# A cross-attention and quantised FFN kernel: output projections packed from eight products to six, moved by a tile, and the last reciprocals by halves

## What was changed

`wvo` and `attn` become 128 rows high, with free axes of 2 groups and 4 places (head h is group h // 4, place h % 4). Rows 0 to 95 of a place hold one head, as before. The three 32-row blocks of the fourth head of each group are copied to rows 96 to 127 of the first three places. `project` and `project_late` then contract 128 rows in six products in place of eight over 96.

For `attn`, the single scaling product at tile 6 becomes, for batches 0 to 5, one over three heads of each group and three of 32 rows that write to rows 96 to 127. For `wvo`, ScalarE makes the three copies in batch 2, before the exponentials of tiles 1, 2 and 5. Batches 6 and 7 and `project_last` stay with 96 rows and eight products.

`project` moves from tile 8 to tile 9, `residual` with it (tiles 10, 11, and its last two steps at tile 0 of the next batch), and `weights_vo` with its copies on ScalarE from tile 9 to tile 11 of batch 1. In `normalise_last`, one reciprocal of 14 columns, which waited for both transposed halves of the sums, becomes two of 7, each of which waits for its own half alone (both still stand behind both transposes); the copies of the result on ScalarE and GpSimd become two each, and the transposes back wait for their own half.

```diff
+PACKED = [(g, j) for g in range(2) for j in range(3)]
-        wvo = sb("wvo", [C, 2, HP, D])
+        wvo = sb("wvo", [128, 2, 4, D])
-        attn = sb("attn", [C, H, 2, S])
-        attn_late = sb("attn_late", [C, H, 2, S])
+        attn = sb("attn", [128, 2, 4, 2, S])
+        attn_late = sb("attn_late", [128, 2, 4, 2, S])
...
-            pool.wait_ge(s.inverted, 1)
-            pool.tensor_copy(inv_t[64:C, :], inv_t[0:32, :]).then_inc(s.inv_third, 1)
-            pool.wait_ge(s.inv_third, 1)
+            for k in range(2):
+                blocks = slice(k * (HQ // 64), (k + 1) * (HQ // 64))
+                pool.wait_ge(s.inverted, k + 1)
+                pool.tensor_copy(inv_t[64:C, blocks], inv_t[0:32, blocks]).then_inc(s.inv_third, 1)
+                pool.wait_ge(s.inv_third, k + 1)
...
+                if b == 2 and t in (1, 2, 5):
+                    j = t // 2
+                    act.activation(wvo[C:128, :, j, :], wvo[32 * j:32 * j + 32, :, 3, :], ACT.Copy).then_inc(s.wvo_copied, 1)
...
-                    if b == 1 and t == 9:
+                    if b == 1 and t == 11:
                         act.wait_ge(s.wvo_made, 1)
...
-                    dve.tensor_tensor(pair[:, :, par, :], p_o[par][0:C, 0:HQ].rearrange("p (h i) -> p h i", i=S),
-                                      inv[:, :].rearrange("p (h i) -> p h i", i=S), ALU.mult)\
-                        .then_inc(s.attn_made, 1)
+                    heads = p_o[par][0:C, 0:HQ].rearrange("p (g j i) -> p g j i", j=4, i=S)
+                    factors = inv[:, :].rearrange("p (g j i) -> p g j i", j=4, i=S)
+                    if b < B - 2:
+                        last = dve.tensor_tensor(pair[0:C, :, 0:3, par, :], heads[:, :, 0:3, :], factors[:, :, 0:3, :], ALU.mult)
+                        for j in range(3):
+                            rows = slice(32 * j, 32 * j + 32)
+                            last = dve.tensor_tensor(pair[C:128, :, j, par, :], heads[rows, :, 3, :], factors[rows, :, 3, :],
+                                                     ALU.mult)
+                    else:
+                        last = dve.tensor_tensor(pair[0:C, :, :, par, :], heads, factors, ALU.mult)
+                    last.then_inc(s.attn_made, 1)
...
-                def invert():
-                    for k in range(2):
-                        dve.wait_ge(step[k], 1)
-                    dve.reciprocal(inv_t[0:32, :], den_t[:, :].rearrange("p (k j) -> p k j", j=32)[:, :, 0]).then_inc(s.inverted, 1)
+                def invert(k, cols, blocks, heads):
+                    dve.wait_ge(step[k], 1)
+                    dve.reciprocal(inv_t[0:32, blocks], den_t[:, cols].rearrange("p (k j) -> p k j", j=32)[:, :, 0])\
+                        .then_inc(s.inverted, 1)
...
-                    if b in (2, 4) and t >= T - 3:
-                        for step in ((0,), (1,), (2, 3))[t - (T - 3)]:
-                            residual((b - 2) // 2, step)
+                    if b in (2, 4) and t >= T - 2:
+                        residual((b - 2) // 2, t - (T - 2))
+                    if b in (3, 5) and t == 0:
+                        residual((b - 3) // 2, 2)
+                        residual((b - 3) // 2, 3)
...
             def project(p):
                 pe.wait_ge(s.attn_made, 2 * p + 2)
-                for h in range(H):
-                    last = pe.matmul(p_o[1][0:TOK, 0:D], attn[:, h, :, :].rearrange("c b i -> c (b i)"), wvo[:, h % 2, h // 2, :],
-                                     start=(h == 0), stop=(h == H - 1))
+                if p == 0:
+                    pe.wait_ge(s.wvo_copied, 5)
+                for n, (g, j) in enumerate(PACKED):
+                    last = pe.matmul(p_o[1][0:TOK, 0:D], attn[:, g, j, :, :].rearrange("c b i -> c (b i)"), wvo[:, g, j, :],
+                                     start=(n == 0), stop=(n == 5))
...
-                if b in (2, 4) and t == 8:
+                if b in (2, 4) and t == 9:
                     project((b - 2) // 2)
...
-                if b == 1 and t == 9:
+                if b == 1 and t == 11:
                     weights_vo()
```

More of the change, by code:

```diff
@@ L524, in _ @@
                 else:
-                    if b == 1 and t == 9:
+                    if b == 1 and t == 11:
                         act.wait_ge(s.wvo_made, 1)
                         for par, bank in enumerate((p_o[0], p_x)):
-                            act.activation(wvo[:, par, :, :], bank[0:C, 0:HP * D].rearrange("p (j c) -> p j c", c=D), ACT.Copy)\
-                                .then_inc(s.wvo_copied, 1)
+                            act.activation(wvo[0:C, :, par::2, :], bank[0:C, 0:HP * D].rearrange("p (g j c) -> p g j c", g=2, c=D),
+                                           ACT.Copy).then_inc(s.wvo_copied, 1)
                     if n == LO_DVE[0]:
@@ L533, in _ @@
                         act.wait_ge(s.lo_dve_made, lo_before(n, LO_DVE))
-                    if n == T + 9:
+                    if n == T + 11:
                         act.wait_ge(s.wvo_copied, 2)
@@ L548, in _ @@
                     .then_inc(s.sig_spread, 1)
-            act.wait_ge(s.inverted, 1)
-            act.activation(inv_t[32:64, :], inv_t[0:32, :], ACT.Copy).then_inc(s.inv_second, 1)
+            for k in range(2):
+                blocks = slice(k * (HQ // 64), (k + 1) * (HQ // 64))
+                act.wait_ge(s.inverted, k + 1)
+                act.activation(inv_t[32:64, blocks], inv_t[0:32, blocks], ACT.Copy).then_inc(s.inv_second, 1)
             act.wait_ge(s.late_projected, 1)
@@ L705, in columns @@
                     dve.transpose(den_t[:, cols], p_o[1][C:128, cols]).then_inc(step[k], 1)
-                def invert():
-                    for k in range(2):
-                        dve.wait_ge(step[k], 1)
-                    dve.reciprocal(inv_t[0:32, :], den_t[:, :].rearrange("p (k j) -> p k j", j=32)[:, :, 0]).then_inc(s.inverted, 1)
+                def invert(k, cols, blocks, heads):
+                    dve.wait_ge(step[k], 1)
+                    dve.reciprocal(inv_t[0:32, blocks], den_t[:, cols].rearrange("p (k j) -> p k j", j=32)[:, :, 0])\
+                        .then_inc(s.inverted, 1)
                 def rows(k, cols, blocks, heads):
-                    dve.wait_ge(s.inverted, 1)
-                    dve.wait_ge(s.inv_second, 1)
-                    dve.wait_ge(s.inv_third, 1)
+                    dve.wait_ge(s.inverted, k + 1)
+                    dve.wait_ge(s.inv_second, k + 1)
+                    dve.wait_ge(s.inv_third, k + 1)
                     dve.transpose(inv[:, cols], inv_t[:, blocks].unsqueeze(2).to_broadcast([C, n_blocks, 32]))\
@@ L720, in scale @@
                     cols = slice(first * S, (first + n_heads) * S)
-                    dve.tensor_tensor(attn[:, first:first + n_heads, 1, :],
+                    dve.tensor_tensor(attn[0:C, first // 4, first % 4:first % 4 + n_heads, 1, :],
                                       p_o[1][0:C, cols].rearrange("p (h i) -> p h i", i=S),
@@ L728, in normalise_last @@
                 columns(*halves[1])
-                invert()
+                invert(*halves[0])
+                invert(*halves[1])
                 rows(*halves[0])
@@ L1046, in project_late @@
                 pe.matmul(p_o[0][0:TOK, 0:D], ident[0:TOK, 0:TOK], xb[:, p, :], start=True, stop=False)
-                for h in range(H):
-                    last = pe.matmul(p_o[0][0:TOK, 0:D], attn_late[:, h, :, :].rearrange("c b i -> c (b i)"),
-                                     wvo[:, h % 2, h // 2, :], start=False, stop=(h == H - 1))
+                for n, (g, j) in enumerate(PACKED):
+                    last = pe.matmul(p_o[0][0:TOK, 0:D], attn_late[:, g, j, :, :].rearrange("c b i -> c (b i)"),
+                                     wvo[:, g, j, :], start=False, stop=(n == 5))
                 last.then_inc(s.late_projected, 1)
@@ L1058, in project_last @@
                     pe.wait_ge(s.last_attn_made, min(1 + h // 2, 3))
-                    last = pe.matmul(p_x[0:TOK, 0:D], attn[:, h, :, :].rearrange("c b i -> c (b i)"), wvo[:, h % 2, h // 2, :],
-                                     start=False, stop=(h == H - 1))
+                    last = pe.matmul(p_x[0:TOK, 0:D], attn[0:C, h // 4, h % 4, :, :].rearrange("c b i -> c (b i)"),
+                                     wvo[0:C, h // 4, h % 4, :], start=False, stop=(h == H - 1))
                 last.then_inc(s.projected, 1)
@@ L1066, in weights_vo @@
                 pe.wait_ge(s.attn_made, 1)
-                pe.wait_ge(s.lo_dve_made, lo_before(T + 9, LO_DVE))
+                pe.wait_ge(s.lo_dve_made, lo_before(T + 11, LO_DVE))
                 for j in range(HP):
```

## What the kernel has to compute

```python
def xattn(x, context, Wq, Wk, Wv, Wout, bout):       # x: 8 x 56 x 128, context: 8 x 1500 x 96
    q = (x @ Wq).reshape(b, n, HEADS, DIM_HEAD)      # 8 heads of 64
    k = (context @ Wk).reshape(b, m, HEADS, DIM_HEAD)
    v = (context @ Wv).reshape(b, m, HEADS, DIM_HEAD)
    sim = jnp.einsum('bihd,bjhd->bhij', q, k) * SCALE
    attn = jax.nn.softmax(sim, axis=-1)
    out = jnp.einsum('bhij,bjhd->bihd', attn, v).reshape(b, n, HEADS * DIM_HEAD)
    return out @ Wout + bout
...
x = x + xattn(layernorm(x), ctx_768, Wq, Wk, Wv, Wout, bout)
x = x + ffn(layernorm(x), clip_x, clip_down, w_gate, w_up, w_down)
```

## Baseline

| what | us |
|---|---|
| median of 3 runs | 183.70 (183.59 to 187.56) |
| the profiled execution: its time | 184.08 |
| its span, first to last instruction | 182.1 |
| time of it outside the span | 2.0 |

### Profiler output for the unedited kernel

One profiled execution on the slowest core, in us unless ns is written; L12 is line 12 of the kernel. 1 busy time (PEld: TensorE's weight loads), 2 busy tenths in 40 slices (PEclk: granted clock), 3 DMA queues, 4 the chain that ended last, 5 costly groups with the idle time before them and its releaser, 6 DMA issues.

```text
span 182.1 us, 2921 instructions
## 1 busy us (share of the span) xinstructions
PE 173.9 (95%) x891; PEld 143.5 (79%) x891; DVE 140.6 (77%) x325; ACT 131.3 (72%) x278; POOL 126.8 (70%) x131
## 2 busy tenths in 40 slices
PE   7899999999999999999999999999999999998783
PEld 3564678888888889888888898888888888897431
DVE  6686668969956894879878948798879679948784
ACT  3376997778877884778778847787877788756532
POOL 5298399889968887689987855899688665624010
PEclk9999999999999999999999999999999999999999
DMA  5677910080026000620080006300400000000001
GB/s 155 178 200 209 236 46 4 0 239 20 0 80 173 0 0 4 201 53 2 0 237 20 2 0 182 75 0 0 129 0 2 4 0 0 0 0 4 2 0 50
DMA packets 8331, 11.41 MB, mean 63 GB/s; under 512 B 4276, under 2 KB 6516, under 8 KB 8316
## 3 DMA queue, kind: packets, MB, share of 16 engines
q1 hardware_dynamic: 7900, 10.83, 22.7%
q10 hardware_dynamic: 416, 0.40, 0.8%
HBM read 10.97 MB, written 0.23 MB: 62 GB/s over the span
## 4 chain that ended last, share of the span: by engine, by line
PE 84%; DVE 6%; DMA 3%; ACT 2%; issue 1%; POOL 1%; SPq 1%; DVEq 0%; POOLq 0%; ACTq 0%
PE p_n L1025 11%; PE p_sw L998 11%; PE p_n L1033 11%; PE p_n L1027 11%; PE p_sw L1006 11%; PE p_sw L999 11%; PE p_m L984 10%; DMA ctxT_in<-ctxT_d 3%; PE p_n L1039 2%; PE p_m L968 1%; DVE h_flat L893 1%; PE p_n L968 1%; PE p_sw L1097 1%; PE p_n L1097 1%; ACT q_hi L473 1%
## 5 line engine op out<-in xcount | busy, mean ns | idle before, releaser
L358 POOL TENSOR_TENSOR e_lo<-e_full,e_hi 125x448 fp32r<-125x448 f32 x48 | 55.8, 1162 | 27.2 <-ACT e_full L522 25.0
L657 DVE TENSOR_REDUCE chunk_max<-p_m 112x1 f32<-112x500 f32 x84 | 56.2, 672 | 21.9 <-PE p_m L984 20.8
L519 ACT ACTIVATE e_hi<-p_sw 125x448 fp32r<-125x448 f32 x96 | 52.4, 546 | 28.3 <-PE p_sw L1006 28.2
L998 PE MATMUL p_sw<-q_hi,ctxT_lo 96*125 96x448 f32 x96 | 35.9, 374 | 0.7 <-ACT silu L476 0.4
L1025 PE MATMUL p_n<-e_hi,ctx_hi 125*128 125x448 f32 x96 | 36.1, 376 | 0.0
L1006 PE MATMUL p_sw<-q_hi,ctxT_hi 97*125 97x448 f32 x96 | 35.5, 369 | 0.0
L999 PE MATMUL p_sw<-q_lo,ctxT_hi 96*125 96x448 f32 x96 | 35.1, 366 | 0.0
L1033 PE MATMUL p_n<-e_lo,ctx_hi 125*128 125x448 f32 x96 | 35.1, 365 | 0.0
L1027 PE MATMUL p_n<-e_hi,ctx_lo 125*96 125x448 f32 x96 | 35.0, 365 | 0.0
L672 DVE TENSOR_TENSOR e_lo<-p_n,e_hi 125x448 fp32r<-125x448 f32 x48 | 29.5, 614 | 4.2 <-ACT p_n L536 4.2
L984 PE MATMUL p_m<-ctxT_hi,q_hi 96*112 96x500 f32 x84 | 32.2, 391 | 0.0
(11 more groups left out here) (242 smaller groups left out, 199.6 us busy)
## 6 DMA issues: line engine op xcount, KB each, us to landing
ctx_in<-ctx_d SPq DMA_DIRECT2D x8, 504.0 KB
ctxT_in<-ctxT_d SPq DMA_DIRECT2D x7, 562.5 KB, 5.9
ctxT_in<-ctxT_d SPq DMA_DIRECT2D x3, 187.5 KB, 5.0
ctx_in<-ctx_d SPq DMA_DIRECT2D x8, 58.5 KB
q_hi<-maxima SPq DMA_DIRECT2D x28, 0.4 KB, 1.9
wout<-wout_d SPq DMA_DIRECT2D x1, 256.0 KB, 8.2
wqkT<-wqkT_d SPq DMA_DIRECT2D x1, 224.0 KB, 4.9
wvT<-wvT_d SPq DMA_DIRECT2D x1, 192.0 KB, 6.8
```

What stands on the lines that cost most here:

```text
L358: pool.tensor_tensor(e_lo[:, k, :], e_full[:, k, :], e_hi[:, k, :], ALU.subtract)\
L519: act.activation(e_hi[:, k, :], p_s[n % 2][0:KT, 0:HQ], ACT.Exp, scale=SCALE)\
L657: dve.reduce_max(chunk_max[:, c // NM, c % NM:c % NM + 1], p_mb[c % NM][0:GQ, 0:MC], AX.X)\
L998: pe.matmul(o, ctxT_lo[b % 2][:, keys], q_hi[0:C, b, :], start=True, stop=False)
```

## Measured

New time over old: 0.994, so faster.

The changed kernel takes 182.43 us (median of 5 runs, 182.22 to 182.54), the kernel before 183.59 us beside it (5 runs, 183.34 to 187.56). The ratio is 0.994 with a 95% interval of 0.993 to 0.995. Timed again later, the changed kernel took 182.34 to 182.46 us, ratio 0.993 (0.991 to 0.995). The forecast was 182.6 us. A gain of 0.6% is under the 2% at which a difference counts as faster here, but the interval is narrow enough to tell it from no change.

The account below looks back on a forecast made before the run. TensorE was taken to bound the loop and VectorE's chain the end. Savings of 0.87 us in the loop and 0.21 at the end, 1.08 together, take the median 183.70 to 182.6 us; range 182.2 to 183.5, chance 0.74.

Parts of the forecast that it names:

- The loop is bound by TensorE: Loop from batch 1 on: TensorE never idle, so four instructions fewer in each of two `project` calls save 0.87 us.
- rival 2: Projections: products over 128 rows cost 4 / 3 as much, the loop gains nothing, 183.5 us; chance 0.06.
- `project_late` saves nothing: End stage: its 0.44 us less TensorE work vanishes in TensorE's wait for VectorE's scaled heads; counted at nothing.
- The small products cost 0.45 us of VectorE's time per batch: Scaling at tile 6: the new set holds VectorE 0.98 us for 0.53, with 0.19 per small product; hidden.
- The cover is 1.79 us: Read in batch 3: VectorE may lose 0.22 + 0.46 + 1.11 us at tile 6 before TensorE stands still.
- The moves are worth nothing: Weight product from tile 9 to 11 in batch 1: 0.36 us left as before, nothing lost or won.
- The moved copy of `residual`: Tile 0 of batches 3 and 5: may take 0.96 us for 0.22 beside GpSimd's subtraction; counted at nothing.
- rival 3: Moved `residual` copy waits for two GpSimd subtractions, 2.0 us; TensorE stands 0.2 us in two batches, 183.0 us; chance 0.06.
- The reciprocals by halves: Tail: first reciprocal starts 0.18 us sooner and is 0.03 shorter, 0.21 us gained; bounds 0.10 to 0.24.
- Rival 1: Tail: GpSimd's copy, not the reciprocal, sets the transpose, so only the loop's gain comes, 182.8 us; chance 0.10.
- Rival 4: Tile 6: small products blocked about 1 us each, VectorE loses 2.9 us per batch, 189.2 us; chance 0.04.

Follow-up runs that it names:

- e1_pack_only: Changed kernel with the one reciprocal of 14 columns and its whole copies back, so packing and moves alone: 182.63 and 182.88 us.
- e4_late_eight: Changed kernel with batches 4 and 5 scaled in one product and `project_late` back at eight products over 96 rows: ratio 0.994 to the kernel before.
- e5_one_more: Changed kernel with one unused VectorE reduction more ahead of each scaling in batches 1 to 6: ratio 0.999 to the kernel before.
- e6_three_more: Changed kernel with three unused VectorE reductions more ahead of each scaling: 188.43 to 188.79 us, ratio 1.027 to the kernel before.
- e2_again: Kernel before with only the reciprocals and copies by halves, run for a trace: 183.81 us (1 run), end stretch 19.63 us.
- e9_same_rows: Changed kernel with six unused 32 x 112 products between the scaling product and its three small ones, three on changing rows, three on rows 0 to 31: 191.57 us.

## Review

### Why the prediction was right, and which terms were off

The gain is 183.59 - 182.43 = 1.16 us by the medians and 0.95 + 0.24 = 1.19 in the traces, for a forecast of 1.08. That is a little over the upper bound of 1.11 that the sum had; the range held, as it allowed for the scatter of the runs. The mechanism was the one forecast. But two sizes on VectorE were wrong, its loss and its cover, and that the loss stayed under the cover is luck, as the third and fourth points show.

- **The loop is bound by TensorE, and TensorE work taken out there shortens the run by as much.** Right: 0.87 forecast, 0.95 found. The step stayed at 0.11 us over 128 rows, so rival 2 fell; e1_pack_only shows the whole gain without the reciprocals. The two projections alone give the forecast to the hundredth (1.66 to 1.23 us in batch 2, 1.67 to 1.23 in batch 4). The other 0.08 lies in the steps of products around them and is not explained; batch 2 alone differs by 0.05 between executions with the same code in it (18.76 and 18.81).
- **`project_late` saves nothing.** Right, by e4_late_eight.
- **The small products cost 0.45 us of VectorE's time per batch.** Mis-sized: 0.85. The step of 0.19 was taken from two products on the same rows; these three go to other rows than they come from, and hold VectorE until they end, as does what follows. The full 0.27 a product is what holds, with gaps of 0.01 to 0.03 us between them and the 0.08 of overlap with the reduction lost. The prediction had a row for this and misread it: of the reciprocals that are spread over three blocks it said that they show no extra time. In the kernel before, VectorE in order of time, they are

```profile
44.71 0.74 DVE L683 RECIPROCAL inv_t<-den_t 32x14 f32<-32x14 f32 x3
```

One takes 0.23 us, so three in 0.74 stand end to end with 0.02 to 0.03 us between them: nothing overlaps where the result moves to another block. That the loss didn't show in the time is due to the cover.

- **The cover is 1.79 us.** Nearly right where it was read, in batch 3: e5_one_more's 1.38 left no trace there (nor in batch 5), and e6_three_more shows 1.64. Wrong as one figure for six batches. Batch 1 has about 1.03 us (the weight product's wait for `p_x`) and batch 6 about 0.91 (the maxima of batch 7). The prediction looked at neither, and reckoned with 1.79 - 0.45 = 1.34 us to spare; there were 0.06 to 0.18, or a little more. The forecast held because 0.85 is still below both, and that is luck.
- **The moves are worth nothing.** The step said "nothing lost or won" of the weight product, and gave the projection's move no price. True beside the kernel before, but only as the other side of the longer scaling: with the packed scaling and without its move, the projection loses 0.70 us of the 0.95 and the weight product 0.66 to 0.71. With one of them left out, the change is worth a quarter of a per cent (0.997 and 0.998), not six tenths.
- **The moved copy of `residual`, up to 0.96 us, is hidden.** Right: 0.81, and batches 3 and 5 are not longer; rival 3 fell.
- **The reciprocals by halves give 0.21 us at the end.** Right: 0.24 to 0.27, at or just over the upper bound of 0.24, by an earlier start of 0.16 (0.18 forecast) and 0.09 less from there to GpSimd's copy, where 0.03 was forecast: the first reciprocal took 0.15 us, not 0.20. Rival 1 fell by e2_again. I had set a rule of the Trainium skill against it (VectorE: DVE Perf Modes, "The DRAIN you can't avoid"), by which the tail wins 0.13 at most. The same section says that an instruction which is not held starts earlier, and the prediction left this out; the trace agrees, as the reciprocal starts 0.06 us before the transposes end.
- **Rival 4**, slower by blocked products, fell: 0.27 us each in all 18. But e6_three_more shows what it describes, and the point that the prediction gave for it, 0.70 us per small product, was too high. e5_one_more has a loss of 1.38 us per batch, as products of (1.38 + 0.53 - 0.41) / 3 = 0.50 us would bring, and with it nearly all of the gain was gone (0.999).

### What to carry to other kernels

Where one engine is never idle, taking out its work pays in full only as long as the work that is added elsewhere stays under its cover, and that cover must be read in each stage in which the work is added, not in one: here it was about 1.64, 1.03 and 0.91 us in batches whose scaling is the same code. Splitting an instruction of VectorE into pieces on other groups of 32 rows costs their full durations and the overlap with what follows, so two pieces on one group are cheaper than two on different ones. And a chain that waits for two halves is shortened by letting the first half go on before the second is even begun: 0.25 us by halving the reciprocal, another 0.18 by the order alone.

### What was not expected of the hardware

- Products of VectorE of 0.25 to 0.27 us follow each other at 0.18 to 0.19 us on the same 32 rows and at 0.27 to 0.29 on changing ones (e9_same_rows).
- After a wait, TensorE's first product of 448 columns takes 0.47 us for 0.37 (91.73 and 92.29 in e6_three_more), and the next starts 0.31 us behind it (92.60) for 0.20; so a wait costs TensorE 0.1 us more than its length. The same stands behind a projection, where TensorE doesn't wait: 0.45 us at 70.07 in the changed kernel, and 0.29 to the next start (70.36). What the two places share is not shown.
- The transfer of the maxima, issued at 147.87 in e5_one_more, lets the score product that reads it start only at 149.75, 1.9 us later, although VectorE was done with them at 147.84.
